# Weighting gathered rows on ScalarE, and even column pairs in two dense stages of a graph kernel

**Trace summary.** How to read it: one execution, slowest core, us unless ns; L and a number is a source line. 1 busy time by engine, 2 the same in 40 slices (tenths; PEclk the granted TensorE clock), 3 DMA queues, 4 the chain that set the end, 5 groups by cost and what they waited for, 6 DMA issues and landing times. The chain is left out here.

```text
span 8063.3 us, 84596 instructions
## 1 busy us (share of the span) xinstructions
PE 4438.3 (55%) x22286; PEld 2818.1 (35%) x22286; DVE 4811.4 (60%) x9073; ACT 810.4 (10%) x2511; POOL 4872.3 (60%) x4964
## 2 busy tenths in 40 slices
PE   3266666666666666332000999934444444446999
PEld 2254445445444444331000544422222222222232
DVE  8799999999999999668950000223333333335555
ACT  1011111111111111010000000001111111110000
POOL 6577777777777777677776000177777777762000
PEclk7555555555555555555555999856666666667999
DMA  9633333333333333300100988533333333333333
GB/s 343 224 99 99 99 99 99 99 100 102 100 99 99 99 99 99 108 14 1 32 0 13 394 315 313 201 91 106 106 105 104 104 106 106 105 93 95 124 106 108
DMA packets 466394, 968.21 MB, mean 120 GB/s; under 512 B 166592, under 2 KB 250008, under 8 KB 446383
## 3 DMA queue, kind: packets, MB, share of 16 engines
q1 hardware_dynamic: 303822, 831.07, 28.5%
q0 software_dynamic: 159280, 118.46, 8.0%
q10 hardware_dynamic: 3128, 16.61, 0.6%
HBM read 594.05 MB, written 371.65 MB: 120 GB/s over the span
## 5 line engine op out<-in xcount | busy, mean ns | idle before, releaser
L743 POOL DMA_INDIRECT ga_rows<-table,all_src x1568 | 1545.5, 986 | 530.9 <-issue 476.6
L130 POOL DMA_INDIRECT adj<-gr_value,gr_cell x1568 | 1531.8, 977 | 494.4 <-issue 481.0
L1277 POOL DMA_INDIRECT em_rows<-table,em_index x1568 | 1481.6, 945 | 486.9 <-issue 445.0
L125 DVE TENSOR_SCALAR_CACHE_REDUCE gr_same<-gr_key,gr_query 128x784 bf16<-128x784 f32 (+31 forms) x1568 | 1186.1, 822 | 1.8 <-issue 1.3
L1344 PE MATMUL li_acc<-li_adj,li_parts 128*64 128x512 f16 (+1 forms) x5733 | 672.8, 371 | 690.2 <-DMA li_adj<-adj 668.4
L1711 DVE TENSOR_TENSOR_SCAN em_run<-em_flags,em_run,em_ps_m 128x512 f32<-128x512 bf16 x196 | 250.8, 1279 | 1337.9 <-PE em_ps_m L1692 1337.9
L1261 PE MATMUL ga_ps_r<-all_ident,ga_scaled 128*128 128x128 f32 x2352 | 583.9, 420 | 756.9 <-DVE ga_run L923 756.9
L1261 PE MATMUL em_ps_r<-all_ident,em_rows 128*128 128x128 f32 x784 | 218.6, 434 | 1120.3 <-DMA em_rows<-table,em_index 1120.3
L1261 PEld LDWEIGHTS ga_ps_r<-all_ident,ga_scaled 128*128 128x128 f32 x2352 | 473.9, 223 | 846.2 <-issue 829.8
L923 DVE TENSOR_TENSOR_SCAN ga_run<-ga_keep,ga_entry,ga_ps_r 128x512 f32<-128x512 bf16 x588 | 730.1, 1270 | 64.5 <-DVE ga_entry_d L918 38.3
L1261 PE MATMUL ga_ps_b<-all_ident,ga_run 128*128 128x128 f32 x2352 | 590.8, 401 | 301.0 <-ACT ga_back L806 301.0
(11 more groups left out here) (367 smaller groups left out, 6351.1 us busy)
## 6 DMA issues: line engine op xcount, KB each, us to landing
li_adj<-adj SPq DMA_DIRECT2D x147, 1632.0 KB, 8.9
sums_heads<-ga_back SPq DMA_DIRECT2D x196, 816.0 KB, 3.6
adj<-gr_zero SPq DMA_DIRECT2D x102, 784.0 KB, 4.6
filled<-gr_zero SPq DMA_DIRECT2D x196, 256.0 KB
em_fill<-filled SPq DMA_DIRECT2D x196, 256.0 KB, 3.5
em_flags<-flags SPq DMA_DIRECT2D x392, 128.0 KB
sums<-em_back SPq DMA_DIRECT2D x196, 256.0 KB, 2.1
dt_adj<-adj SPq DMA_DIRECT2D x49, 896.0 KB, 4.6
```

The source lines that it names most:

```text
L125: return nc.vector.tensor_scalar(self.same[:, slot, 0:upto], self.key[:, run, 0:upto], self.query[:, run, at], 0.0, ALU.is_equal, ALU.add, ...
L130: return pool.indirect_dma_start(d["adj"], bass.IndirectOffsetOnAxis(self.cell[:, run, e:e + 1], 0), self.value[:, run, e:e + 1], None)
L743: pool.indirect_dma_start(rows[:, b, u * TW:(u + 1) * TW], None, d["table0"], bass.IndirectOffsetOnAxis(m.src[:, c * U + u:c * U + u + 1], ...
L1277: pool.indirect_dma_start(rows[:, b, slot(u) * D:(slot(u) + 1) * D], None, table, bass.IndirectOffsetOnAxis(index[:, b, u:u + 1], 0)).then ...
```

**Old kernel.**

| | before |
|---|---|
| median of 3 runs (lowest to highest) | 8060.02 us (8057.51 to 8063.48) |
| the profiled execution: its time, its span | 8065.07 us, 8063.3 us |
| mean granted TensorE clock | 0.647 of full speed |
| busy: VectorE, GpSimd | 4811.4 us (60%), 4872.3 us (60%) |
| busy: TensorE matmul, ScalarE | 4438.3 us (55%), 810.4 us (10%) |
| first layer's edge loop, by the first and last product of rows and weights | 330.7 to 3323.8 us |
| dense products of the second layer | 4434.0 to about 5180 us |
| product stage of the fourth layer | 7347.9 to 8052 us |

**Reference program.**

```python
h = relu(layernorm(x))                       # before every layer
# 1: attention with 3 heads
logits = leaky_relu(a_src[src] + a_dst[dst] + a_edge)
ex     = exp(logits - segment_max(logits, dst)[dst])
alpha  = ex / segment_sum(ex, dst)[dst]
out    = segment_sum(alpha[:, :, None] * xs[src], dst)      # then two dense layers with norms
# 2: three times over
x = segment_sum(x[src], dst) / maximum(counts, 1)[:, None]
# 3: segment_max over the edges of a two-layer network of (x_i, x_j - x_i)
# 4: dot products
a     = sum(h[src] * h[dst], axis=-1, keepdims=True)
neigh = segment_sum(h[src] * a, dst)
x     = x + neigh @ fc_weight.T
```

**Patch.**

- First layer: the products of gathered rows and weights are made by ScalarE instead of VectorE. VectorE had one instruction of 128 x 512 for each head and chunk, three in a chunk; ScalarE has 8 for each head, each of 128 x 64 with the weight as the scale of a partition, 24 in a chunk.
- Second layer: the lower half of the partitions takes the first 26 of 49 column blocks (3,328 columns), the upper half the other 23 (2,944) and the 256 border columns. Before, it was 7 chunks of 512 (3,584 columns) below, and 5 chunks, a remainder of 128 and the border columns above.
- Fourth layer: the near pass takes 24 column blocks instead of 28, as 6 pieces of 512 instead of 7; the far pass takes 27 instead of 23, as 6 pieces of 512, one of 256 and one of 128, instead of 5 of 512 and one of 384. The far result is turned in sets of 7 blocks instead of 8.

```diff
-UPPER = -(-COLS // 2)
+LOWER = 26
+UPPER = -(-LOWER * P // CHUNK)
...
-FIRST = 7
-CHUNKS_IN = (FIRST, COLS - FIRST)
-UPS = tuple(-(-n // 2) for n in CHUNKS_IN)
-BANKS = (0, UPS[0])
-NEAR = FIRST * CHUNK // P
-FAR_SETS = [(lo, min(lo + 8, NB)) for lo in range(NEAR, NB, 8)]
+NEAR = 24
+SPLIT = NEAR * P
+WIDTHS = (SPLIT, WCOL - SPLIT)
+BANKS = (0, 3)
+TURNED = 3
+FAR_SETS = [(lo, min(lo + 7, NB)) for lo in range(NEAR, NB, 7)]
...
                     nc.scalar.activation(weight[:, b, :, :], arg[:, b % 2, :, :], ACT.Exp).then_inc(weight_ready, 1)
+                    act.wait_ge(weight_ready, upto(c))
+                    act.wait_ge(rows_in[b], (r + 1) * (16 * U))
+                    for hd in range(HEADS):
+                        act.wait_ge(rows_t, items(c, hd, 2 * HEADS))
+                        for u in range(U):
+                            st, i = divmod(u, PER)
+                            ins = nc.scalar.activation(scaled[:, b % 2, hd, slot(u) * D:(slot(u) + 1) * D], rows[:, b, u * TW:u * TW + D], ACT.Copy,
+                                                       scale=weight[:, b, i, st * HEADS + hd:st * HEADS + hd + 1])
+                        ins.then_inc(scaled_ready, 1)
...
-                if now := stage(k, j, 3):
-                    c, r, b = now
-                    dve.wait_ge(weight_ready, upto(c))
-                    for hd in range(HEADS):
-                        dve.wait_ge(rows_t, items(c, hd, 2 * HEADS))
-                        nc.vector.tensor_tensor(scaled[:, b % 2, hd, :].rearrange("p (i s w) -> p i s w", i=PER, s=STREAMS),
-                                                rows[:, b, :].rearrange("p (s i w) -> p i s w", s=STREAMS, i=PER)[:, :, :, 0:D],
-                                                weight[:, b, :, :].rearrange("p i (s a) -> p i s a", s=STREAMS)[:, :, :, hd].unsqueeze(3).broadcast_to([P, PER, STREAMS, D]),
-                                                ALU.mult).then_inc(scaled_ready, 1)
...
-        ordered = [k for j in range(UPPER) for k in range(j, COLS, UPPER)]
+        def piece(half, bank):
+
+            lo = half * LOWER * P + bank * CHUNK
+            return slice(half * D, (half + 1) * D), lo, min(CHUNK, (NPAD if half else LOWER * P) - lo)
...
+        ordered = [(half, bank) for bank in range(UPPER) for half in range(2) if piece(half, bank)[2] > 0]
         upper = slice(D, 2 * D)
-        edge_sum, edge_turned = acc[upper, UPPER, 0:RUNS * P], acc[:, UPPER, RUNS * P:RUNS * (P + D)].rearrange("p (r w) -> p r w", w=D)
+        edge_sum, edge_turned = acc[upper, UPPER - 1, 0:RUNS * P], acc[:, UPPER, 0:RUNS * D].rearrange("p (r w) -> p r w", w=D)
...
-                    for k in ordered:
-                        out, bank = place(k)
-                        last = nc.tensor.matmul(acc[out, bank, 0:span(k)], parts[:, h, i, :], adj[:, q % ABUFS, k * CHUNK:k * CHUNK + span(k)],
-                                                start=i == 0 and h == 0, stop=False)
+                    for half, bank in ordered:
+                        out, lo, n = piece(half, bank)
+                        nc.tensor.matmul(acc[out, bank, 0:n], parts[:, h, i, :], adj[:, q % ABUFS, lo:lo + n], start=i == 0 and h == 0, stop=False)
...
+def pieces(half):
+
+
+    lo = half * SPLIT
+    even = [(part, u, lo + (part * TURNED + u) * CHUNK, CHUNK) for u in range(TURNED) for part in range(2)]
+    lo += 2 * TURNED * CHUNK
+    return even + [(0, TURNED, lo, 2 * P), (1, TURNED, lo + 2 * P, P)] if half else even
...
-        order = lambda half: [c for u in range(UPS[half]) for c in (u, u + UPS[half]) if c < CHUNKS_IN[half]]
...
-            items += [(q, half, i, c, None) for c in order(half)]
+            items += [(q, half, i, c, None) for c in pieces(half)]
...
-                lo, hi = half * FIRST * CHUNK, min(WCOL, (half + 1) * FIRST * CHUNK)
-                sp.dma_start(adj[:, q % DBUFS, 0:hi - lo], rows[:, i, lo:hi]).then_inc(adj_in[q % DBUFS], 16)
+                lo, n = half * SPLIT, WIDTHS[half]
+                sp.dma_start(adj[:, q % DBUFS, 0:n], rows[:, i, lo:lo + n]).then_inc(adj_in[q % DBUFS], 16)
```

More of the change, by code:

```diff
@@ L798, in _ @@
             act.sem_inc(back_d_ready, BUFS)
+            act.sem_inc(scaled_ready, HEADS * BUFS)
             def step(k, j):
@@ L890, in _ @@
                 dve.sem_inc(sem, BUFS)
-            dve.sem_inc(scaled_ready, HEADS * BUFS)
             dve.sem_inc(run_ready, HEADS * BUFS)
@@ L1304, in phase_light, with place @@
         rows = d["adj"].rearrange("(b p w) o -> p b (w o)", p=P, w=WCOL)
[L1306 to L1313, removed]
-        ordered = [k for j in range(UPPER) for k in range(j, COLS, UPPER)]
+        def piece(half, bank):
+            lo = half * LOWER * P + bank * CHUNK
+            return slice(half * D, (half + 1) * D), lo, min(CHUNK, (NPAD if half else LOWER * P) - lo)
+        def place(b):
+            half = b >= LOWER
+            bank, o = divmod((b - half * LOWER) * P, CHUNK)
+            return slice(half * D, (half + 1) * D), bank, o
+        ordered = [(half, bank) for bank in range(UPPER) for half in range(2) if piece(half, bank)[2] > 0]
         upper = slice(D, 2 * D)
-        edge_sum, edge_turned = acc[upper, UPPER, 0:RUNS * P], acc[:, UPPER, RUNS * P:RUNS * (P + D)].rearrange("p (r w) -> p r w", w=D)
+        edge_sum, edge_turned = acc[upper, UPPER - 1, 0:RUNS * P], acc[:, UPPER, 0:RUNS * D].rearrange("p (r w) -> p r w", w=D)
         act_banks, dve_banks = [0, 2, 4, 6], [1, 3, 5]
@@ L1357, in _ @@
                 pe.wait_ge(pick_ready, 1)
-                for k in ordered:
-                    out, bank = place(k)
-                    n = span(k)
+                for half, bank in ordered:
+                    out, lo, n = piece(half, bank)
                     for h in range(PARTS):
                         for r in range(RUNS):
-                            last = nc.tensor.matmul(acc[out, bank, 0:n], edge_parts[:, h, r, :], pick[:, r, k * CHUNK:k * CHUNK + n],
+                            last = nc.tensor.matmul(acc[out, bank, 0:n], edge_parts[:, h, r, :], pick[:, r, lo:lo + n],
                                                     start=False, stop=h == PARTS - 1 and r == RUNS - 1)
@@ L1369, in _ @@
                     for b in range(lo, hi):
-                        out, bank = place(b // 4)
-                        o = b % 4 * P
-                        if b == UPPER * 4:
+                        out, bank, o = place(b)
+                        if b == LOWER:
                             last.then_inc(half_t, 1)
@@ L1378, in keep @@
         def keep(copy, bank):
[L1380 to L1384, removed]
+            (_, _, low), (_, _, high) = piece(0, bank), piece(1, bank)
+            if high <= 0:
+                return copy(wide[0:D, bank, 0:low], acc[0:D, bank, 0:low])
+            if high < low:
+                copy(wide[0:D, bank, high:low], acc[0:D, bank, high:low])
+            return copy(wide[:, bank, 0:high], acc[:, bank, 0:high])
         def done(bank):
-            return sum(k % UPPER <= bank for k in range(COLS))
+            return sum(other <= bank for half, other in ordered)
         @block.scalar
@@ L1406, in _ @@
                 for bank in act_banks:
-                    act.wait_ge(edge_added, layer * COLS + done(bank))
+                    act.wait_ge(edge_added, layer * len(ordered) + done(bank))
                     keep(nc.scalar.copy, bank).then_inc(wide_act, 1)
@@ L1442, in _ @@
                 for bank in dve_banks:
-                    dve.wait_ge(edge_added, layer * COLS + done(bank))
+                    dve.wait_ge(edge_added, layer * len(ordered) + done(bank))
                     keep(nc.vector.tensor_copy, bank).then_inc(wide_dve, 1)
@@ L1772, in _ @@
                 nc.vector.tensor_scalar(h, h, 0.0, None, ALU.max).then_inc(h_ready, 1)
-def halves_of(b):
[L1778 to L1782, removed]
+def pieces(half):
[3 more added lines that the diff above has]
+    return even + [(0, TURNED, lo, 2 * P), (1, TURNED, lo + 2 * P, P)] if half else even
+def halves_of(b):
+    half = b >= NEAR
+    (part, bank, lo, n), = [piece for piece in pieces(half) if piece[2] <= b * P < piece[2] + piece[3]]
+    return part, BANKS[half] + bank, b * P - lo
 def phase_dot(nc, m, d):
@@ L1789, in phase_dot @@
         s = Scope(nc, ctx, "dt")
-        adj = s.sb("adj", [P, DBUFS, FIRST * CHUNK], F16)
+        adj = s.sb("adj", [P, DBUFS, max(WIDTHS)], F16)
         node, x = m.h, m.x
@@ L1794, in phase_dot @@
         prod = s.sb("prod", [P, PBUFS, CHUNK])
-        wide = s.sb("wide", [P, sum(UPS), CHUNK])
+        wide = s.sb("wide", [P, 2 * TURNED + 1, CHUNK])
         fc = s.sb("fc", [P, 2, D])
@@ L1808, in phase_dot @@
         steps = [(half, i) for half in (1, 0) for i in range(NB)]
-        width = lambda half, c: min(CHUNK, WCOL - (half * FIRST + c) * CHUNK)
-        order = lambda half: [c for u in range(UPS[half]) for c in (u, u + UPS[half]) if c < CHUNKS_IN[half]]
```

(40 more changed lines are left out.)

**After the run.** New time over old: 0.9854, so faster.

The kernel after takes 7943.69 us (median of 4 runs, 7942.38 to 7946.53), the kernel before 8060.84 us (4 runs, 8057.51 to 8063.48): a ratio of 0.9854, 95% interval 0.9841 to 0.9866, 117 us faster. The spans of the two profiled executions differ by 121.2 us, since that of the kernel before ran 4 us above its median. The first rows are the engines' busy time from the page of after (busy us, share of the span, instructions).

A forecast was written before the change was run, and what follows sets the result against it. GpSimd was taken to bound the first layer's edge loop and TensorE the dense products. 63 + 44 + 16 = 123 us, taken as 118, gave 7942 us; no range was given, only another side at 8137 us.

The forecast's parts named there:

- the edge loop: First layer: GpSimd sets the pace; eight gathers without VectorE's products on top save 0.32 us a chunk, 63 us in 196.
- the second layer: Dense products: TensorE never rests; 7.1% fewer columns in the lower half give 47 us over three layers, counted as 44.
- the product stage: Fourth layer: the near pass saves 75 us, the far pass gains a short pair for 50 to 60; net 16 us.
- the 5 us taken off without a reason: Whole kernel: the terms sum to 123 us, but the prediction took 118, for 7942 us.
- The other side: Edge loop: ScalarE's 24 small copies at twice the price make gathers wait for buffers, 0.7 us more a chunk; 8137 us.
- the cut to 44: Second layer: 44 us counted instead of 47, as loads must run at about 400 GB/s; 425 was reached.
- the widest half: Second layer: the lower half's columns set the time; 3,328 instead of 3,584 is 7.1% of about 222 us a layer.
- The near pass: Product stage: six even pieces at 6.13 us instead of seven at 7.66 save 1.54 x 49 = 75 us.
- The far pass: Product stage: gains a short pair, which costs 50 to 60 us.
- The short pair: Far pass of the product stage: by columns half of 2.04 us and some overhead.

**Why the prediction was right.**

The forecast was 7942 us, made of 63 us for the edge loop, 44 for the second layer and 16 for the product stage: 123 us, of which 118 were taken without a reason given. The kernel takes 7943.69, from 8060.84. By the traces the three gave 60.7, 49.3 and 8.8 us, and a stretch that the change does not touch 2.4 us, together 121.2; the profiled execution of the kernel before ran 4 us above its median. The three mechanisms came as forecast. That the time is met within 2 us is luck: the terms were off by -2.3, +5.3 and -7.2 us, 4 us too much in sum, and the 5 us taken off without a reason happened to cover it.

**The edge loop: right, and for the reason given.** The main cause of the gain, 60.7 of the 121.2 us, is that three products per chunk, of two SBUF operands each, no longer run on VectorE while GpSimd issues its gathers. The forecast was that GpSimd sets the pace, that freeing 2.06 us of VectorE in a chunk is worth nothing by itself, and that the products held up the gathers by 0.32 us in a chunk. The gathers of the whole launch are 1490.0 us of work now where they were 1545.5, 0.28 us less in a chunk, with nearly the same median, and the distance from the first to the last shrank by as much, from 2997.2 to 2941.0 us. The size was a little too high: the forecast took the mean gather to fall to the old median of 0.947 us; it fell to 0.950. So the mechanism gave 56 us of the 63. The other 4.5 of the 60.7 lie outside the gathers, 3.1 of them ahead of the first, which started between 290.2 and 294.5 us in the six kernels that were profiled.

With the products alone put back on VectorE the kernel took 8003.62 us. With three idle products added to the kernel after it took 8002.52 us, and with as much VectorE time in counting instructions of one SBUF operand 7949.88 us. So it is the form of the instruction that costs the 59 us; as much load on VectorE in the other form costs 6 at most, and 2 by the end of the edge loop. VectorE was 92% busy in that loop and still not what bounded it: the sign was that it waited for gathered rows, 145.8 us between 600 and 3200 us, while GpSimd waited for nothing but its issue.

The Trainium skill, SBUF — State Buffer, section Who interferes with whom, says that a VectorE instruction with two SBUF inputs contends with a GpSimd instruction that reads SBUF, while one with at most one SBUF input, outside its two-port modes, does not. The runs agree: the mean gather, which takes its list of source rows from SBUF, was 0.988 us with the idle products of two SBUF operands and 0.951 with the counts of one. The same section says that ScalarE never waits on another engine for its access to SBUF. The trace agrees: the 24 products there took 5.84 us beside the gathers, and the gathers stayed at 0.950.

**The other side, the gathers waiting for buffers at 8137 us, did not come.** It needed ScalarE's products at twice the price of its other small copies. They take 5.84 us in a chunk, and GpSimd's waits for them are 0.3 us at the longest, the size of its issue. The Trainium skill, ScalarE: Activation LUTs, section What ACT_TABLE_LOAD costs, has a formula for one such instruction with one operand per partition: 186 + 93 + 0.833 x 64 = 332 ns, less 93 ns back to back, an estimate. The trace agrees, with 0.333 us for one and 0.243 us for each of 24 in a row.

**The second layer: right, a little low.** The forecast was 7.1% of 222 us per layer, 47 us, cut to 44 lest the loads fall behind. The products gave 662.2 - 616.9 = 45.3 us; the loads kept up at 398 GB/s, so the cut to 44 was not needed. The ends of the layers, for which the forecast had no term, gave the other 4.0. Of these 1.5 are luck: at one of the three ends of the kernel before the granted clock was 0.61 over 4 us, and the matmuls there took 10.79 us where the other two took 9.25. That the widest half sets the time is shown: with 128 columns moved from the upper to the lower half the products took 23.5 us more, which is 441 times 128 columns at 2.4 GHz.

**The product stage: the mechanism right, one term mis-sized.** The near pass was to save 75 us and saved 68.2 (396.7 to 328.5). The far pass was to cost 50 to 60, of which the net of 16 took 59, and cost 59.6 (305.1 to 364.7). So 8.6 us were left of 16. The short pair was priced by its columns plus some overhead, and it needed the overhead: 256 columns are half of 512 but the pair takes 1.21 us of 2.07, 58%. What was off is the near pass. Six pieces were priced at 6.13 us, by a count of 142 products in 145 us of the far pass; they took 6.21 (145 products in 150 us), which is 3.8 us in 49 row blocks. The turning of the far result, which falls into this pass, had no term: TensorE turns 25 node blocks there instead of 21, 25.2 us instead of 21.1, while the border sums, on fewer columns, fell from 7.1 to 5.4 us. Together that is 6.2 of the missing 7 us.

**What to carry to other kernels.**

Ask of a loop which engine waits only for its own issue, and look at how its instructions' times are spread: a median of 0.947 us under a mean of 0.987 says that some are being held up, and the timeline says by what. An instruction can be worth moving because of whom it blocks, even from an engine with time to spare; a filler of the same length in another form tells blocking from load. Where two halves of an array work side by side, count the columns of the wider half, borders included, and do not price a short leftover pair by its columns alone: here half of the columns took 58% of the time.

**What was not expected of the hardware.**

The granted TensorE clock at the end of a dense layer differed between executions of the same matmuls, after the same two gaps of 0.47 and 1.56 us. In the kernel after it was 1.00 (2.4 GHz) at all three ends, and 78 matmuls took 8.61 us each time. With the products put back on VectorE, and the second layer untouched, it was 0.61 and 0.58 over the first 4 us of two ends, mostly the level of 1.2 GHz, and the same matmuls took 10.30 us there and 8.61 at the third. What decided it was not found.
